# First attention's row maxima from the high parts alone, the two halves of the keys on the two halves of the array's rows

## The diff under test

The pair of matmuls for the maxima contracts over the 64 rows of the high parts alone: the first half of the keys with high queries and high keys on rows 0 to 63, the second half with the high queries of `q2` and the high keys of `k1` on rows 64 to 127. The maxima are therefore of scores without the low parts. Since `b_job` now reads `q2` of its unit, which still may be in use by earlier ones, `q2` gets a third buffer `Q2X` (in space shared with other buffers), which GpSimd clears before the units; `move_q` is issued right behind `move_k`, ahead of a unit's other transfers, and `b_job` waits for it.

```diff
         def q2_of(u):
-            return QK[:, (9 + u % 2) * S:(10 + u % 2) * S]
+            return Q2X[:, :] if u % 3 == 2 else QK[:, (9 + u % 3) * S:(10 + u % 3) * S]
...
-        moved_q = [sem(f"moved_q{i}") for i in range(2)]
+        moved_q = [sem(f"moved_q{i}") for i in range(3)]
...
             for v in range(NU):
                 if v + 2 < NU:
                     move_k(v + 2)
+                    if v:
+                        sp.wait_ge(ring1_ready, RING1_NO["C", v - 1, KB - 1] + 1)
+                    move_q(v + 2)
...
                 if v:
                     spread_rec(v - 1)
-                if v + 2 < NU:
-                    sp.wait_ge(ring1_ready, RING1_NO["C", v, KB - 1] + 1)
-                    move_q(v + 2)
...
             ones_rows(2)
+            nc.gpsimd.memset(q2_of(2)[0:D1].bitcast(F32), 0.0).then_inc(consts, 1)
...
                 if i == 0:
                     pe.wait_ge(ll_done, 4 * u + 4)
                     pe.wait_ge(moved_k[u % 3], 16 * (u // 3 + 1))
+                    pe.wait_ge(moved_q[u % 3], 16 * (u // 3 + 1))
                 if w:
                     pe.wait_ge(rowmax, w)
                 for hh in range(2):
-                    mm = pe.matmul(B1[:, hh, :], q1_of(u)[:, P * i:P * i + P], k1_of(u)[:, HALF * hh:HALF * hh + HALF],
-                                   start=True, stop=True)
+                    at = slice(D1 * hh, D1 * hh + D1)
+                    mm = pe.matmul(B1[:, hh, :], (q1_of(u), q2_of(u))[hh][at, P * i:P * i + P],
+                                   k1_of(u)[at, HALF * hh:HALF * hh + HALF], start=True, stop=True)
                 mm.then_inc(b_ready, 1)
```

More of the change, by code:

```diff
@@ L64, in tower @@
         WL = sb("WL", [P, 2, 2, P], F32R)
-        W2LC = sb("W2LC", [P, 4 * C], F32R)
         WP1 = sb("WP1", [P, 2, PAIRS, C])
@@ L71, in tower @@
         NM2 = sb("NM2", [P, 2, KB, 2])
-        DRO = sb("DRO", [P, 3 * HALF])
+        with nc.sbuf_tensor("DRO", [P, 3 * HALF], F32) as DRO:
+            pass
+        sb("DROA", [P, 2 * HALF])
+        with nc.sbuf_tensor("Q2X", [P, S], F32R) as Q2X:
+            pass
+        sb("DROB", [P, HALF])
+        W2LC = sb("W2LC", [P, 4 * C], F32R)
         RQ = sb("RQ", [P, 2 * P])
@@ L386, in move_q @@
             def move_q(u):
-                sp.dma_start(q2_of(u)[D1:P].bitcast(F32), q1_of(u)[0:D1].bitcast(F32)).then_inc(moved_q[u % 2], 16)
+                sp.dma_start(q2_of(u)[D1:P].bitcast(F32), q1_of(u)[0:D1].bitcast(F32)).then_inc(moved_q[u % 3], 16)
             def spread_rec(u):
@@ L477, in _ @@
                 if n == 6:
-                    sp.wait_ge(consts, 10 + 2)
+                    sp.wait_ge(consts, 11 + 2)
                 store_pair(n)
@@ L565, in _ @@
             nc.gpsimd.memset(BIG[0:QB, 10880:11392], 1.0).then_inc(consts, 1)
-            pool.wait_ge(consts, 10 + 2)
+            pool.wait_ge(consts, 11 + 2)
             for i in range(2):
                 nc.gpsimd.memset(QK[64:MROW, 6 * S + F * i:6 * S + F * i + F].bitcast(F32), 0.0).then_inc(consts, 1)
-                pool.wait_ge(consts, 10 + 3 + i)
+                pool.wait_ge(consts, 11 + 3 + i)
             for b in range(B):
@@ L1049, in _ @@
             dve.sem_inc(wfc_done, 1)
-            dve.wait_ge(consts, 10 + 2 + 2)
+            dve.wait_ge(consts, 11 + 2 + 2)
             note(nc.vector.tensor_copy(Zh[0:64], Mh[0:64, 0:F].bitcast(F32)))
@@ L1208, in c_job @@
                 if u == 2 and i == 0:
-                    pe.wait_ge(consts, 10)
+                    pe.wait_ge(consts, 11)
                 if i == 0:
                     pe.wait_ge(m1_written, u + 1)
-                    pe.wait_ge(moved_q[u % 2], 16 * (u // 2 + 1))
+                    pe.wait_ge(moved_q[u % 3], 16 * (u // 3 + 1))
                 slot1_free(k)
@@ L1384, in proj2 @@
                 mm.then_inc(proj_ready, 1)
-            pe.wait_ge(consts, 10 + 1)
+            pe.wait_ge(consts, 11 + 1)
             pe.wait_ge(q2_low, 16)
```

## What the kernel has to compute

```python
qkv = jnp.einsum('bnd,od->bno', x, qkv_w) + qkv_b      # B = 2, N = 1024, 192 channels
q, k, v = (heads(t) for t in jnp.split(qkv, 3, axis=-1))   # 12 heads of 64
scores = jnp.einsum('bhnd,bhmd->bhnm', q, k) / jnp.sqrt(jnp.float32(H))
attn = jax.nn.softmax(scores, axis=-1)
out = jnp.einsum('bhnm,bhmd->bhnd', attn, v)
```

## Where the time went without the edit

| | before |
|---|---|
| median of 3 runs | 1319.46 us (1318.84 to 1321.82) |
| the profiled execution's own time | 1322.7 us |
| its span in the profile | 1320.9 us |
| TensorE busy | 1109.9 us, 84% |
| VectorE, ScalarE, GpSimd busy | 825.5, 648.0, 475.1 us |
| maxima's matmuls (L1182), 384 | 124.2 us busy, 405 ns each |
| VectorE row maximum (L903), 192 | 233.5 us busy, 1216 ns each |
| scores' matmuls (L1216, L1217), 384 each | 172.0 and 152.7 us busy |
| values' matmuls (L1231), 768 records | 207.3 us busy, 617 ns each |

### Profiler output for the unedited kernel

One profiled execution on the slowest core, in us unless ns is written; L12 is line 12 of the kernel. 1 busy time (PEld: TensorE's weight loads), 2 busy tenths in 40 slices (PEclk: granted clock), 3 DMA queues, 4 the chain that ended last, 5 costly groups with the idle time before them and its releaser, 6 DMA issues.

```text
span 1320.9 us, 14696 instructions
## 1 busy us (share of the span) xinstructions
PE 1109.9 (84%) x5484; PEld 609.0 (46%) x5484; DVE 825.5 (62%) x1246; ACT 648.0 (49%) x793; POOL 475.1 (36%) x224
## 2 busy tenths in 40 slices
PE   2557999999999999999999646977877777867998
PEld 2555454444445444444444634622222222226888
DVE  5655766766776677677664374678888887616000
ACT  2443545444544444454453142157777776744233
POOL 3122766765667576577677020040000000002400
PEclk8679999999999999999999878569999999987999
DMA  5933121211211111211110006501111111010000
GB/s 136 129 101 106 34 55 24 56 47 33 56 40 40 48 48 33 56 48 30 51 24 16 9 19 204 202 0 69 41 36 68 42 38 37 5 27 1 24 13 12
DMA packets 45314, 68.10 MB, mean 52 GB/s; under 512 B 11238, under 2 KB 32041, under 8 KB 45017
## 3 DMA queue, kind: packets, MB, share of 16 engines
q1 hardware_dynamic: 32700, 60.89, 17.3%
q10 hardware_dynamic: 12544, 6.29, 1.6%
HBM read 26.15 MB, written 20.45 MB: 35 GB/s over the span
## 4 chain that ended last, share of the span: by engine, by line
PE 68%; DVE 17%; ACT 5%; issue 5%; SPq 2%; DMA 2%; ACTq 0%; POOL 0%; DVEq 0%; POOLq 0%
PE PS L1231 13%; PE PS L1216 8%; PE PS L1182 7%; PE PS L1363 6%; PE PS L1217 6%; PE PS L1317 6%; DVE MC L1001 5%; PE PS L1157 5%; PE PS L1467 4%; PE PS L1430 3%; PE PS L1350 2%; DVE STAT L821 2%; DVE MC L903 2%; PE PS L1305 1%; PE PS L1280 1%
## 5 line engine op out<-in xcount | busy, mean ns | idle before, releaser
L556 POOL TENSOR_TENSOR PA<-PA 128x1024 f32<-128x1024 f32 x144 | 344.2, 2390 | 56.4 <-ACT PA L695 49.3
L903 DVE TENSOR_REDUCE MC<-PS 128x1 f32<-128x1024 f32 x192 | 233.5, 1216 | 148.2 <-PE PS L1182 146.8
L695 ACT ACTIVATE PA<-PS 128x1024 f32<-128x1024 f32 x192 | 195.6, 1026 | 204.0 <-PE PS L1217 203.4
L1001 DVE TENSOR_REDUCE MC<-PS 128x1 f32<-128x512 f32 x384 | 247.1, 686 | 62.4 <-PE PS L1317 62.4
L748 ACT ACTIVATE PA<-PS 128x1024 f32<-128x1024 f32 x192 | 194.3, 1024 | 75.8 <-PE PS L1350 70.2
L1231 PE MATMUL PS<-PA,V 128*64 128x512 f32 x768 | 207.3, 617 | 17.9 <-ACT DRO L677 9.4
L1216 PE MATMUL PS<-QK 128*128 128x512 f32 x384 | 172.0, 448 | 0.0
L1317 PE MATMUL PS<-QK 64*128 64x512 f32 x384 | 105.6, 542 | 63.8 <-DVE MC L1001 55.7
L519 POOL COPY BIG<-BIG 128x256 f32<-128x256 f32 x12 | 4.8, 402 | 418.6 <-ACT BIG L629 418.6
L1217 PE MATMUL PS<-QK 128*128 128x512 f32 x384 | 152.7, 398 | 0.0
L1216 PEld LDWEIGHTS PS<-QK 128*128 128x128 f32 x384 | 72.4, 189 | 135.2 <-issue 85.4
(11 more groups left out here) (158 smaller groups left out, 1401.5 us busy)
## 6 DMA issues: line engine op xcount, KB each, us to landing
QK<-QK SPq DMA_DIRECT2D x48, 256.0 KB, 2.9
VD<-BIG ACTq DMA_DIRECT2D x16, 384.0 KB, 3.2
V<-VD SPq DMA_DIRECT2D x12, 512.0 KB, 3.8
DRO<-RQ SPq DMA_DIRECT2D x192, 32.0 KB, 1.8
QK<-QI SPq DMA_DIRECT2D x12, 512.0 KB, 3.6
QK<-KI SPq DMA_DIRECT2D x12, 512.0 KB, 4.6
KI<-PA SPq DMA_DIRECT2D x12, 384.0 KB, 7.6
QI<-QK SPq DMA_DIRECT2D x6, 384.0 KB, 6.9
```

The lines of the kernel that those rows point to most:

```text
L556: nc.gpsimd.tensor_tensor(psum_of(u), prob(g), psum_of(u), ALU.add).then_inc(psum_step, 1)
L695: nc.scalar.activation(prob(g).rearrange("p (x n) -> p x n", x=2), slot(k), ACT.Exp, scale=D1 ** -0.5)\
L903: nc.vector.tensor_reduce(MC[:, u % 2, i:i + 1], B1, AX.XY, ALU.max, negate=True).then_inc(rowmax, 1)
L1001: nc.vector.tensor_reduce(MC2[:, n % 2, i, e, hh:hh + 1], PS[:, (2 * w + e) % 3, :], AX.X, ALU.max)\
```

## Timing with the edit

About level: a run takes 0.44% more time than it did.

| | before | after |
|---|---|---|
| median | 1319.46 us (9 runs, 1316.33 to 1321.82) | 1326.13 us (9 runs, 1320.89 to 1326.62) |
| profiled execution / its span | 1322.7 / 1320.9 us | 1322.06 / 1320.2 us |
| ratio | | 1.0044 (1.0027 to 1.0060) |

The forecast was 1285 us. Timed once more beside the kernel before, the changed kernel gave 1.0039 (1.0023 to 1.0054). So the small loss is real, and the expected 34 us did not come.

The account below looks back on a forecast made before the run. The prediction took TensorE to bound the kernel between about 200 and 700 us. Its sum was 1319.5 - 42 (shorter pairs) + 8 (loss coming back) = 1285.5 us, taken as 1285 us, 8 times in 10 between 1275 and 1299 us.

Parts of the forecast that it names:

- The step that failed: Maxima matmuls, 192 pairs: each hands over after 0.34 us instead of 0.56 us, saving 0.22 us, 42 us in all.
- what was to come back: Loss at each of 24 units' starts and where the next unit's first projection waits for VectorE: 7 to 11 us.
- the chain of waits at the start of a unit: Block's maximum, two output products, ScalarE's copy, then the waiting matmul: about 0.22 us of each of 24 units lost.
- The stretch: Between about 200 and 700 us: TensorE bounds the kernel, busy 96.86 us of 100 at the full granted clock.
- The halves run side by side: In the new maxima pair, each half of the keys has 64 rows of its own and both run together.
- the added wait: Wait for the moved queries: should cost nothing, the transfer being issued about a unit ahead, thanks to the third buffer.
- The rival that was named: Moved queries land late, every unit waits about 2.9 us: 70 us against 42 saved, 1347 us; chance of slower 0.04.

## Review

### Why the prediction was wrong

**The main cause.** The pair of 64-row matmuls saves about 0.04 us a block and not 0.22, since it adds a change of the array's tile shape between the 128-row matmuls of the scores and the maxima. That leaves 8.1 us in the 24 units, and they are lost again. In five of the units VectorE also splits the weights of later heads (two subtractions that make their low parts). In the changed kernel these splits are held up by GpSimd's additions in all five, in the kernel before in two, and TensorE waits for the row maximum behind them: 9.0 us more. With those splits left out of both kernels the change is 11.5 us faster (1317.69 to 1306.16 us); with them done by GpSimd the changed kernel takes 1311.24 us in place of 1324.57 us.

**The step that failed: the new pair hands over after 0.34 us in place of 0.56 us, so 0.22 us are saved, 192 times, 42 us.** The 0.34 us was the distance between two pairs of 64 rows in the second attention, where the neighbour behind has the same shape. It left out two prices. In the first attention matmuls of another shape, 128 x 64, stand behind the pair, and the pair held the array for 0.43 us before they could start; this price of leaving the shape was already in the 0.56 us of the 128-row pair, so the two numbers were not alike, and the pair itself saves 0.13 us. And it is entered from matmuls of 128 x 128, which cost 0.33 us from the matmul before in place of 0.23. Together 0.76 us against 0.79 us before. With both halves forced onto the same rows it was 0.97 us: the halves do overlap (worth 0.21 us), and the shape costs 0.18 us more than that of 128 rows. The 0.18 us take back nearly all of the 0.21. An ordinary unit went from 25.30 to 24.97 us, 0.33 us for 8 blocks; the estimate was 1.8 us, before what was to come back. The Trainium skill says in "TensorEngine Tiling (Array Packing)", section "Key Properties": changing the tiling mode, not just the tile, drains TensorE. The trace agrees: the weights for the 64-row tiles begin to load only when their matmul does, where before the change the load began 0.23 us ahead of its matmul.

**A term that was missing: what a shorter block does to VectorE and GpSimd.** The forecast named only the chain of waits at the start of a unit, 7 to 11 us of loss. No such loss shows: eight pairs at 0.04 us make 0.3 us, and the unit without a split gained 0.33 us. It did not look at the units that are longer than the others, though the trace of the kernel before had two at 28.89 and 27.61 us. A split is two VectorE subtractions of two SBUF operands, 0.42 us each where no addition of GpSimd's runs. Beside GpSimd's additions of 2.38 us, the two took about 2.2 us when they got through together behind one addition, and 4.4 to 4.5 us when each waited for one of its own. In the second case TensorE stood for about 2 us at the next pair and the unit lost 2.2 to 3.6 us. The kernel before stalled in two of five units in its trace, the changed one in five of five in both traces, the one with the pair on the same rows in none. The splits cost 14.0 us in the changed kernel and 5.0 us before, against 8.1 us gained; 2.6 us of the 14.0 and 1.3 of the 5.0 come from stretches of 3.4 us at a granted clock of 1.2 GHz, behind two of the five stalls and behind one of the two.

GpSimd's pause between two additions tells the cases apart in all 25 such splits of the five traces that have them on VectorE: 0.14 to 0.19 us in the 15 that stalled, 0.19 to 0.42 us in the 10 that did not (186 and 188 ns where the two groups come nearest). With the quicker TensorE, ScalarE's probabilities are ready when GpSimd wants the next ones, and the pause shrinks to 0.14 us. No run changed the pause and nothing else, so this last link is read from the traces. "SBUF — State Buffer" in the Trainium skill, section "Who interferes with whom", says that a VectorE instruction with two SBUF inputs contends with a GpSimd instruction that reads SBUF. The traces agree: the splits are lengthened to the ends of the additions, from 0.8 us for the two to 2.2 and 4.5 us, and the row maxima, which read PSUM, stay at 1.2 us.

**What held.** The stretch is bound by TensorE at the full clock. The halves run side by side. The third buffer, the earlier transfer of the queries and the added wait cost nothing that shows: with the matmuls alone back on 128 rows the kernel measured 1.000 (0.9976 to 1.0023) of the kernel before. The rival that was named, late queries at 2.9 us a unit, did not happen.

**What stays open.** The first attention's units are 0.9 us longer in the trace of the changed kernel, while the medians differ by 4.8 to 6.7 us. Part may be that other executions of the kernel before stall less often than the one that was traced, since its median is 3 us below that execution; this is not shown. Without the splits the medians differ by 11.5 us and the units by 8.1. Here the traces have most of the rest: 1.3 us are gained ahead of the first unit's transposes, where the first maxima are made, and 1.5 us behind the last's. But that last part of the span also varies by itself: it took 621.4 us in one trace of the changed kernel and 624.4 us in the other, and between 1100 and 1125 us the mean granted clock was 0.92 in the first and 0.71 in the second. What sets the clock there, and why it falls behind some stalls and not behind others of the same length, was not followed.

### What to carry to other kernels

Packing two small matmuls side by side saves one matmul's streaming, here 0.21 us, but between neighbours of another shape each visit cost 0.18 us. Take the price from a place where the same changes of shape happen, ahead of the pair and behind it. Several packed pairs behind one another should share that cost; no run here shows it. When the engine that bounds a loop gets quicker by little, look at the units that are slower than the rest, and ask which meeting of two other engines makes them so: a small operation that shares a resource with a long one can cost more than the gain. Here it helped to put the small operations on the engine of the long ones: 13.3 us less.

### What the runs showed of the hardware that was not expected

- Between 128 x 128 and 128 x 64 tiles, a pair of 64-row tiles cost 0.18 us more than a pair of 128-row ones that streams as many columns, nearly the 0.21 us that the overlap of two matmuls of 512 columns gives.
- Two subtractions of 0.42 us each took 4.4 to 4.5 us beside GpSimd's additions, or 2.2 us. A pause of GpSimd of 0.14 to 0.19 us went with the first, one of 0.19 us or more with the second. GpSimd took 0.73 us for one of the subtractions in its own stream.
- Behind three of the seven stalls of about 2 us in the first traces of the two kernels, TensorE's granted clock was 1.2 GHz for 3.4 us, which cost 1.3 us more.
- A slower pair (both halves on the same rows) freed the kernel of all these stalls, so that 1.5 us more for each ordinary unit cost only some 20 us in the end.
